# A macaron block on one core: the order of all five engine programs laid out anew, and both layer norms applied by ScalarE

### What is the reference?

```
x = x + 0.5 * ffn(layernorm(x)); x = x + attn(layernorm(x)); x = x + 0.5 * ffn(layernorm(x))
ffn(x):  fp4 quantize and dequantize x and weights in blocks of 16 along the last dim
         h = silu(x Wg^T) * (x Wu^T)          # 256 -> 704
         return fp4(h) fp4(Wd)^T              # 704 -> 256
attn(x): q = x Wq^T + bq; k = x Wk^T + bk; a = softmax(q k^T / 16)
         a = I + a - mean(a); return a x
```

### What was edited?

The mathematics and the number of tiles, queries, fronts and afronts stay. What is written out anew is each engine's `emit`. The table gives one slot of each engine, in order; [t2] is "of the tile two slots old", [q] a query, [f] a front, [a] an afront; a step without an item of that age is absent in a slot.

The norm is rewritten as rstd * x + (-mean * rstd). GpSimd computes the shift of 128x4 once, ScalarE applies it. The core of the diff:

```diff
+        f_shift = sb("f_shift", [P, TILES])
+        a_shift = sb("a_shift", [P, TILES])
...
-                    for t in range(TILES):
-                        g.tensor_scalar(f_xn[:, t * D:(t + 1) * D], src[:, seq % 2, t, :], f_nm[:, t:t + 1],
-                                        f_rstd[:, t:t + 1], ALU.add, ALU.mult).then_inc(f_xn_done.sem, 1)
...
+                    pool.wait_ge(f_rstd_done.sem, f_rstd_done.at(f + 1, pair))
+                    pool.wait_ge(f_nm_done.sem, f_nm_done.at(2 * f + 2, pair))
+                    g.tensor_tensor(f_shift[:, :], f_nm[:, :], f_rstd[:, :], ALU.mult).then_inc(f_shift_done.sem, 1)
...
+                    act.wait_ge(f_shift_done.sem, f_shift_done.at(f + 1, pair))
...
+                    for t in (0, 1):
+                        a_.activation(f_xn[:, t * D:(t + 1) * D], src[:, seq % 2, t, :], ACT.Identity, scale=f_rstd[:, t:t + 1],
+                                      bias=f_shift[:, t:t + 1]).then_inc(f_xn_done.sem, 1)
...
+                    for t in (0, 1):
+                        a_.activation(a_xs[:, t, :], x1[:, b % 2, t, :], ACT.Identity, scale=a_rstd[:, t:t + 1],
+                                      bias=a_shift[:, t:t + 1]).then_inc(a_xs_done.sem, 1)
...
-OUT_TURNS = (("att0", "query", 4), ("down", "tile", 3), ("att1", "query", 4))
-AGES = 5
+OUT_TURNS = (("att0", "query", 5), ("down", "tile", 4), ("att1", "query", 5))
+AGES = 8
...
-                        pe.wait_ge(exp_done.sem, exp_done.at(2 * a, pair))
-                    for i in range(2):
...
-                    ins.then_inc(score_full.sem, 1)
+                        pe.wait_ge(exp_done.sem, exp_done.at(2 * a - 1, pair))
+                    scores(half, 0).then_inc(score_full.sem, 1)
+                    if pair is not None or a >= 1:
+                        pe.wait_ge(exp_done.sem, exp_done.at(2 * a, pair))
+                    scores(half, 1).then_inc(score_full.sem, 1)
```

More of the change, by code:

```diff
@@ L594, in emit @@
+                if s.tile[3] is not None:
+                    n = s.tile[3]
                     pool.wait_ge(rs_done.sem, rs_done.at(n + 1, pair))
@@ new lines, in emit @@
+                if s.front[1] is not None:
+                    f = s.front[1]
+                    ffn, seq = info["front"][f]
+                    src = x0 if ffn == 1 else x2
+                    for t in (2, 3):
+                        a_.activation(f_xn[:, t * D:(t + 1) * D], src[:, seq % 2, t, :], ACT.Identity, scale=f_rstd[:, t:t + 1],
+                                      bias=f_shift[:, t:t + 1]).then_inc(f_xn_done.sem, 1)
+                if s.afront[0] is not None:
+                    b = s.afront[0]
+                    last = [n for n, x in enumerate(info["tile"]) if x == (1, b, 1)][0]
+                    act.wait_ge(out_added.sem, out_added.at(turn_down[last] + 1, pair))
+                    if pair is not None or b >= 1:
+                        act.wait_ge(a_nm_done.sem, a_nm_done.at(2 * b - 1, pair))
+                    for t in (0, 1):
+                        a_.activation(a_scrap1[:, t, :], x1[:, b % 2, t, :], ACT.Copy, accum_out=a_sum[:, t:t + 1]).then_inc(a_sum_done.sem, 1)
@@ new lines, in emit @@
+                if s.tile[2] is not None:
+                    n = s.tile[2]
+                    dve.wait_ge(lifted.sem, lifted.at(n + 1, pair))
+                    v.scalar_tensor_tensor(out=h_t[:, n % 2, :], in0=h_y[:, n % 2, :], scalar=ROUND_MIN,
+                                           in1=h_xq[:, n % 2, :], op0=ALU.max, op1=ALU.add).then_inc(t_done.sem, 1)
+                if s.front[2] is not None:
+                    f = s.front[2]
+                    dve.wait_ge(f_lifted.sem, f_lifted.at(f + 1, pair))
+                    v.scalar_tensor_tensor(out=f_t[:, :], in0=f_y[:, :], scalar=ROUND_MIN, in1=f_xq[:, :],
+                                           op0=ALU.max, op1=ALU.add).then_inc(f_t_done.sem, 1)
@@ new lines, in emit @@
+                if s.tile[2] is not None:
+                    n = s.tile[2]
+                    dve.wait_ge(sh_done.sem, sh_done.at(n + 1, pair))
+                    v.scalar_tensor_tensor(out=h_sl[:, n % 2, :, :], in0=twice(h_s[:, n % 2, 0:FB], FB),
+                                           scalar=h_unit[:, n % 2:n % 2 + 1], in1=h_sh[:, n % 2, :, :],
+                                           op0=ALU.mult, op1=ALU.subtract).then_inc(sl_done.sem, 1)
+                if s.front[2] is not None:
+                    f = s.front[2]
+                    dve.wait_ge(f_t_done.sem, f_t_done.at(f + 1, pair))
+                    v.scalar_tensor_tensor(out=f_q[:, :], in0=f_y[:, :], scalar=ROUND_MIN, in1=f_t[:, :],
+                                           op0=ALU.max, op1=ALU.subtract).then_inc(f_q_done.sem, 1)
@@ L859, in emit @@
+                if s.front[1] is not None:
+                    f = s.front[1]
+                    dve.wait_ge(f_am_done.sem, f_am_done.at(f + 1, pair))
+                    v.tensor_scalar(f_s[:, :], f_am[:, :], 1.0 / 6.0, SMALL, ALU.mult, ALU.max).then_inc(f_s_done.sem, 1)
                 if s.afront[3] is not None:
@@ L871, in emit @@
[L871 to L885 removed]
+                    dve.wait_ge(f_s_done.sem, f_s_done.at(f + 1, pair))
```

744 lines of the change are left out of this document (403 added, 341 removed).

### Where does the old version spend its time?

One profiled execution on the slowest core, in us unless ns is written; L12 is line 12 of the kernel. 1 busy time (PEld: TensorE's weight loads), 2 busy tenths in 40 slices (PEclk: granted clock), 3 DMA queues, 4 the chain that ended last, 5 costly groups with the idle time before them and its releaser, 6 DMA issues.

```text
span 2979.1 us, 44836 instructions
## 1 busy us (share of the span) xinstructions
PE 2164.5 (73%) x12746; PEld 1228.4 (41%) x12746; DVE 2199.0 (74%) x3833; ACT 1491.9 (50%) x3771; POOL 1318.4 (44%) x1399
## 2 busy tenths in 40 slices
...
GB/s 58 46 62 71 81 74 69 81 75 68 85 70 71 79 77 68 87 68 75 77 74 69 85 78 71 71 84 66 77 82 69 73 81 69 74 86 69 68 58 55
DMA packets 741699, 216.03 MB, mean 73 GB/s; under 512 B 706465, under 2 KB 741153, under 8 KB 741409
## 3 DMA queue, kind: packets, MB, share of 16 engines
...
## 4 chain that ended last, share of the span: by engine, by line
DVE 32%; PE 20%; issue 17%; POOL 8%; DMA 7%; ACT 6%; SPq 2%; DVEq 1%; POOLq 0%; ACTq 0%
PE gu_ps L1085 6%; PE out_ps L1158 5%; DVE h_q L972 4%; PE tr_a L1085 4%; DMA pT<-p 4%; PE out_ps L1085 4%; DVE tile_area L956 4%; DVE h_am L947 3%; DMA aT<-xs_lo 3%; POOL tile_area L597 3%; DVE f_t L896 3%; DVE tile_area L926 2%; DVE h_sl L968 2%; DVE x_later L941 2%; POOL a_xs L607 2%
## 5 line engine op out<-in xcount | busy, mean ns | idle before, releaser
L1085 PE MATMUL gu_ps<-wgu_hi,xT 128*128 128x512 f16 (+1 forms) x3072 | 980.5, 382 | 137.7 <-DVE tile_area L926 45.0
L597 POOL TENSOR_TENSOR tile_area<-tile_area,h_rs 128x704 f32<-128x704 f32 x256 | 355.1, 1387 | 917.6 <-DVE h_rs L987 598.6
L1085 PE MATMUL gu_ps<-wgu_lo,xT 128*128 128x512 f16 (+1 forms) x1536 | 587.5, 382 | 0.0
L1085 PEld LDWEIGHTS gu_ps<-wgu_hi,xT 128*128 128x128 f16 x3072 | 317.2, 103 | 493.2 <-issue 103.0
L1085 PE MATMUL out_ps<-xs_hi,pT 128*128 128x256 f16 x1024 | 239.2, 319 | 318.8 <-DMA pT<-p 303.0
L1158 PE MATMUL out_ps<-wd_hi,hT 128*128 128x256 f16 x1536 | 363.5, 280 | 21.8 <-DMA hT<-h_dq 21.8
L1158 PE MATMUL out_ps<-wd_lo,hT 128*128 128x256 f16 (+1 forms) x1536 | 376.7, 280 | 0.0
L748 ACT ACTIVATE tile_area<-gu_ps,gu_unit 128x704 f32<-128x704 f32 x256 | 215.1, 840 | 286.7 <-PE gu_ps L1085 286.5
L926 DVE SCALAR_TENSOR_TENSOR tile_area<-gu_ps,gu_unit,tile_area 128x704 f32<-128x704 f32 x256 | 237.0, 926 | 141.8 <-PE gu_ps L1085 90.0
L1085 PE MATMUL tr_a<-aT,m_hi 128*128 128x512 f16 x256 | 105.0, 503 | 269.3 <-DMA aT<-xs_lo 269.2
L956 DVE SCALAR_TENSOR_TENSOR tile_area<-h_y,tile_area 128x704 f32<-128x704 bf16 x256 | 245.8, 960 | 44.2 <-ACT h_y L790 42.7
...
## 6 DMA issues: line engine op xcount, KB each, us to landing
...
hT<-h_dq SPq DMA_TRANSPOSE x256, 3.1
pT<-p SPq DMA_TRANSPOSE x128, 3.1
xT<-f_dq SPq DMA_TRANSPOSE x64, 4.3
...
```

The costliest lines, as they stand in the source:

```text
L597: g.tensor_tensor(blocks(h_xq[:, n % 2, :], FB), blocks(hid[:, n % 2, :], FB), per_block(h_rs[:, n % 2, 0:FB], FB), ALU.mult).then_inc(xq_ ...
L1085: ins = t_.matmul(dst, x, y, start=(i == 0), stop=(i == len(todo) - 1))
```

### How long did it take before?

| | |
|---|---|
| median of the runs | 2983.21 us |
| the profiled execution | 2980.94 us, of which span 2979.1 us |
| granted TensorE clock, mean | 0.888 |
| busy, TensorE / VectorE / ScalarE / GpSimd | 2164.5 / 2199.0 / 1491.9 / 1318.4 us |
| busiest engine's share of the span | 74% |

### Faster or slower?

Change in run time: -19.1%.

The changed kernel takes 2415.57 us, the median of four runs (2398.07 to 2424.25), against 2983.26 us of the kernel before beside it (2982.44 to 2989.23): a ratio of 0.8086, 95% interval 0.8039 to 0.8133.

A forecast was written before the change was run, and what follows sets the result against it. No engine is full, so waits bound the kernel, mainly two holes in VectorE's iteration. Slots 68.8 plus stretching 5.8 and 0.2 per slot make 76.2 us; 30 iterations plus 306 give 2592 of span, 2596 median; range 2420 to 2840.

The forecast's parts named there:

- I leave it at 5.8, the old iteration's own: VectorE instructions running longer than usual: 5.8 us per iteration, kept from the old iteration, bounded at 3 to 9.
- issue gaps: Time between instructions in each slot: 0.2 us per slot, as the old undisturbed window 6→7 shows at most.
- The ends: Start and the four half-empty iterations: 318 us before, about -15 for shrinking holes, about +3 at the start: 306.
- 3→4: Window between the hid multiplications of slots 3 and 4: 7.4 us, before 15.7, with att0 not stalling any more.
- 1→2: Window between hid of slots 1 and 2: VectorE load 10.0, qT_hi1 0.9 late, reserve 0.8: 11.7 us, before 13.5.
- 4→5: Window between hid of slots 4 and 5: set by ScalarE's chain, then f_am, f_s, f_rs: 9.8 us, before 8.7.
- share of the removed readers: Twelve GpSimd norm instructions removed take a quarter of the stretching along: 1.5 us per iteration, 45 us in all.
- 0→1: Window between hid of slots 0 and 1: aT lo ahead of hT in SyncE gives 8.8 us, before 17.5.
- rival A: Chains stay late: TensorE stands 2 to 3 us at each att0 and the projection; span 2820, 2650 to 2850; chance 0.23.
- The norm on ScalarE: Twelve 128x256 instructions at 0.3 to 0.4 us each, plus small means: ScalarE gains 4.3 us, to about 51.
- Rival B: Nearly VectorE alone: stretching falls by the readers' share, reserves are not needed; 70 us per iteration, 2405; chance 0.08.
- Rival C: ScalarE's silu waits behind qT0, f_y, norms and exps, holding hid: 101 us per iteration, span 3340, slower; chance 0.10.

The follow-up runs named there:

- experiment 3: Looked for what decides stretching; counted each VectorE instruction's loop time above its kind's shortest tenth, per iteration: 6.2 us in the kernel before, 3.0 in the changed kernel.
- b_atlo: The kernel before with one edit in SyncE's order: the transposition of xs_lo goes ahead of the slot's hT; 2829.46 us (ratio 0.9495).
- a_scores: The changed kernel with one edit in TensorE's order: the second query's scores go ahead of the down product; 2407.64 us (ratio 0.8062).
- a_normpool: The changed kernel with both norms given back to GpSimd, all orders kept; 2468.41 us (ratio 0.8258).
- b_norm: The kernel before with both layer norms moved from GpSimd to ScalarE, old order kept; 3029.58 us (ratio 1.0146).

### Why was the prediction wrong in size?

**The step that failed** is "I leave it at 5.8, the old iteration's own": the term for stretching, which measured 1.4. The 1.6 for issue gaps on top of it was the smaller part. The slots added up to 68.8 and measured 68.7 in the iteration shown. On these the forecast set 7.4 us; the mean iteration is only 1.7 above the one shown. By VectorE's own account 76.2 was 61.8 of load, 5.8 of stretching and 8.6 idle, and it came out as 61.8, 1.4 and 7.2. The miss of 5.8 us is 4.4 of stretching and 1.4 of idle time; 30 iterations of it make 174 of the 180 us. (By the count of experiment 3 the 4.4 are 2.8 of stretching, 5.8 against 3.0, and 1.6 of load, 61.8 against 60.2.) The ends were forecast at 306 and are 2416.0 - 30 x 70.4 = 304. That the slots' sum agrees to 0.1 us is in part luck: 3→4 came out 2.8 longer than forecast, 1→2 and 4→5 shorter by 1.6 each, and the iteration shown is a short one.

**What stood in its place.** Stretching isn't a property of the load, and could not be carried over with it. It belongs to pairs: an instruction of VectorE with two inputs in SBUF, or a tensor_scalar, that begins while GpSimd reads. The new order breaks about half of them by time. The lines that show it, in the loop, before and then after (busy us, mean ns):

```profile
L956 DVE SCALAR_TENSOR_TENSOR tile_area<-h_y,tile_area 128x704 f32<-128x704 bf16 x216 | 206.9, 958 | 35.0 <-ACT h_y L790 34.1
...
L968 DVE SCALAR_TENSOR_TENSOR h_sl<-h_s,h_unit,h_sh 128x88 f16<-128x88 f32 x216 | 117.6, 545 | 0.0
L896 DVE SCALAR_TENSOR_TENSOR f_t<-f_y,f_xq 128x1024 f32<-128x1024 bf16 x54 | 95.4, 1766 | 0.0
```

```profile
L975 DVE SCALAR_TENSOR_TENSOR tile_area<-h_y,tile_area 128x704 f32<-128x704 bf16 x216 | 191.9, 888 | 2.1 <-ACT h_y L720 0.9
...
L985 DVE SCALAR_TENSOR_TENSOR h_sl<-h_s,h_unit,h_sh 128x88 f16<-128x88 f32 x216 | 84.7, 392 | 0.0
L980 DVE SCALAR_TENSOR_TENSOR f_t<-f_y,f_xq 128x1024 f32<-128x1024 bf16 x55 | 66.8, 1214 | 0.0
```

f_t, h_t and h_sl together lose 0.5 x 2 + 0.07 x 8 + 0.15 x 8 = 2.8 us per iteration of the 4.5; dh, dl and h_s give 1.4 more (572 to 491, 636 to 585, 352 to 309 ns). For f_t the lists show why: the old one has f_t behind qT_lo, s_nmax and att0, and xq starts when h_rs of the slot before is done; the new one has h_rs, dh, and then instructions with one SBUF input. The lists could have been read for such pairs instead of bounding the sum at 3 to 9 and keeping 5.8; how near that comes to the sum was not tried.

The prediction cited the Trainium skill, "SBUF — State Buffer", section "Who interferes with whom", only for the share of the removed readers, 1.5 us. By these runs that share is 0.9 or nothing. The same section says that the order of issue and not the shape of the operation decides who is blocked, and that a reduction on this chip never is. The trace agrees with both: xq is the longer one (1.54) where dh came first, f_t (2.35) where xq did, and reductions beside xq keep their time (s_nmax, which reads PSUM, 1.21; f_am, which reads SBUF, 1.21). That was the passage to work from.

**Part by part.**
- *0→1*: right, 8.8 forecast and measured. Of the 8.7 us gained, b_atlo got 5.2 by the one transposition; what made up the rest was not taken apart.
- *1→2*: 10.1 for 11.7. The load of 10.0 was about right (9.84), the 0.9 for a late qT_hi1 and the reserve of 0.8 were not needed.
- *3→4*: 10.2 for 7.4. The layout followed VectorE and ScalarE and took TensorE's list as given. hT was late for the down product, which stands ahead of the scores, a chain that the prediction did not lay out (a_scores, which takes it apart, gets 1.2 us of the slot back). Nor did "att0 does not stall" hold wholly, and the prediction's own numbers spoke against it (pT0 at 15.6, wanted at 14.6): pT still holds TensorE 31 times by 1.9 us, though less than the 2 to 3 at each att0 of rival A.
- *4→5*: 8.2 for 9.8. The forecast let ScalarE's chain end last, with f_am, f_s and f_rs behind it. ScalarE is full (8.16 busy), but its last f_xn is ready 1.3 us before f_am starts, and VectorE, busy for 7.91, sets the slot.
- *The norm on ScalarE*: mis-sized and harmless. One instruction takes 592 ns in the changed kernel, not 0.3 to 0.4 behind its overlap; ScalarE's load rose by 6.4 us per iteration (46.0 to 52.4), not 4.3.
- *Rival B* gave 70 us and 2405, near the measured 70.4 and 2415.57, and had 0.08. Its reserves clause was right. Otherwise it was near by luck: its reason, the readers' share, is refuted by a_normpool, where the readers are back and the stretching is 1.1.
- *Rival C*: f_y's wait fell from 146.3 to 26.3 and f_xn waits 1.0 us each for its shift, so the chains ahead of silu were in time. b_norm shows that the mechanism is real where the order isn't made for it: 43 us slower.
- *What would show it*: the clock is 0.949 (forecast above 0.9), GpSimd 1078.2 (1050), ScalarE 1697.1 (1630), aT no longer waited for, the table loads unchanged at 130; pT is still waited for by 1.9 us each (forecast under 1). VectorE's 2067.1 against 2150 was the sign of the failed term.
